# Context sums and q copied out of PSUM by ScalarE, x normalised by GpSimd: a transformer block on one core

## The edit

Two kinds of copies out of PSUM change their engine: the context sums (`cps` to `craw`, twice a batch, 128x512) and, from batch 1 on, q with its bias (`misc` to `qc`, 128x512). ScalarE does them in place of VectorE, each ahead of the exponentials of its odd slot. The normalisation of x (four operations on 128x128 tiles) goes from VectorE's slot 2 to GpSimd, from batch 2 on, behind the first split of maxima of the iteration and ahead of the masking of the context.

```diff
--- before.py
+++ after.py
@@ -720,6 +720,11 @@
                 elif kind == "xnT":
                     gate(act, ready["v"], b)
                     nc.scalar.copy(xnT[:, :], misc[:, :]).then_inc(taken[kind], 1)
+                elif kind == "q":
+                    if b > 0:
+                        gate(act, s_qp, 3 * b)
+                        nc.scalar.activation(qc[:, :], misc[:, :], ACT.Identity,
+                                             bias=bqs[:, 0:1]).then_inc(taken[kind], 1)
                 elif kind == "xqT":
                     gate(act, ready["up"], TT * b)
                     nc.scalar.copy(xqT[:, :], misc[:, :]).then_inc(taken[kind], 1)
@@ -734,6 +739,13 @@
                     n = FCH[k][1]
                     nc.scalar.copy(hT[0:n, k, :], hidden_place(b, k)[0:n, :]).then_inc(taken[kind], 1)
 
+            def copy_context(b, gp):
+                act.wait_ge(s_pv, 16 * b + 8 * gp + 8)
+                if gp == 0:
+                    gate(act, s_cm, 2 * b)
+                    gate(act, s_dsum, 16 * 2 * b)
+                nc.scalar.copy(craw[:, gp, :], cps[:, :]).then_inc(s_ctx, 1)
+
             def squash(u):
                 kind, b, k = u
                 act.wait_ge(taken["gate"], nth(u))
@@ -758,7 +770,12 @@
                     if "C" in st and (n % 2 == 0 or ended(i, n)):
                         exponential(i, 2 * n)
                         exponential(i, 2 * n + 1)
-                    if n in us and us[n][0] in ("mT", "xnT", "xqT", "gate", "up", "hT"):
+                    if "O" in st and n == 1:
+                        copy_context(i - 1, 1)
+                    if "C" in st and n == 17:
+                        copy_context(i, 0)
+                    if n in us and (us[n][0] in ("mT", "xnT", "xqT", "gate", "up", "hT")
+                                    or us[n][0] == "q" and us[n][1] > 0):
                         take(us[n])
                         if us[n][0] == "gate":
                             squash(us[n])
@@ -859,7 +876,6 @@
                 normalise(1, 1)
 
             def normalise(b, par):
-                gate(dve, ready["xqT"], b - 1)
                 for t in range(TT):
                     r = bass.ds(TT * b + t, 1)
                     last = nc.vector.tensor_scalar(xn[:, par, t:t + 1, :], x_all[:, r, :],
@@ -881,17 +897,12 @@
 
             def take(u):
                 kind, b, k = u
-                if kind not in ("q", "qrot", "k", "v", "gate", "out"):
+                if kind not in ("q", "qrot", "k", "v", "gate", "out") or kind == "q" and b > 0:
                     return
                 dve.wait_ge(s_tanh if kind == "gate" else ready[kind], nth(u))
                 if kind == "q":
-                    gate(dve, s_qp, 3 * b)
-                    if b == 0:
-                        nc.vector.scalar_tensor_tensor(qc[:, :], misc[:, :], bqs[:, 0:1], rq[:, 0, :],
-                                                       ALU.add, ALU.mult).then_inc(taken[kind], 1)
-                    else:
-                        nc.vector.tensor_scalar(qc[:, :], misc[:, :], bqs[:, 0:1], 1.0,
-                                                ALU.add, ALU.mult).then_inc(taken[kind], 1)
+                    nc.vector.scalar_tensor_tensor(qc[:, :], misc[:, :], bqs[:, 0:1], rq[:, 0, :],
+                                                   ALU.add, ALU.mult).then_inc(taken[kind], 1)
                 elif kind == "qrot":
                     nc.vector.scalar_tensor_tensor(qs[:, :], bank(kind, b)[:, :], bqs[:, 1:2], rq[:, 1, :],
                                                    ALU.add, ALU.mult).then_inc(taken[kind], 1)
@@ -935,13 +946,6 @@
                                                 ALU.subtract).then_inc(s_qr1, 1)
                         dve.wait_ge(s_qr1, j + 1)
 
-            def copy_context(b, gp):
-                dve.wait_ge(s_pv, 16 * b + 8 * gp + 8)
-                if gp == 0:
-                    gate(dve, s_cm, 2 * b)
-                    gate(dve, s_dsum, 16 * 2 * b)
-                nc.vector.tensor_copy(craw[:, gp, :], cps[:, :]).then_inc(s_ctx, 1)
-
             def invert_first(b):
 
                 dve.wait_ge(s_dsum, 16 * (2 * b + 1))
@@ -1011,10 +1015,6 @@
                     pair = SLOTS * i + n - 1 + LAG
                     if n % 2 == 0 and 0 <= pair < NB * SLOTS:
                         maximum(pair // SLOTS, pair % SLOTS)
-                    if "O" in st and n == 1:
-                        copy_context(i - 1, 1)
-                    if "C" in st and n == 17:
-                        copy_context(i, 0)
                     if n % 2 and n in us and us[n][0] != "gate":
                         take(us[n])
                     if n % 2 and 0 <= pair < NB * SLOTS:
@@ -1040,8 +1040,8 @@
                         statistics(range(first, min(first + 2, NB * TT)))
                     if i == ROOT_BATCH and n in ROOT_SLOTS:
                         root_step(ROOT_SLOTS.index(n))
-                    if n == 2 and "A" in st and i != -1:
-                        normalise(i + 2, par)
+                    if n == 2 and i == -2:
+                        normalise(0, 0)
                     if n == 5 and "O" in st and i < NB:
                         invert_sums(i - 1)
                     if n == 5 and i == NB:
@@ -1174,9 +1174,25 @@
                 pool.wait_ge(s_rep, 16 * (b + 1))
                 nc.gpsimd.tensor_tensor(ctxn[:, :], ctxn[:, :], rep[:, :], ALU.mult).then_inc(s_ctxn, 1)
 
+            def normalise(b, par):
+
+                pool.wait_ge(ready["xqT"], b - 1)
+                if b < EARLY:
+                    pool.wait_ge(s_rstd, 3)
+                else:
+                    pool.wait_ge(s_root, ROOT_STEPS)
+                for t in range(TT):
+                    r = bass.ds(TT * b + t, 1)
+                    last = nc.gpsimd.tensor_scalar(xn[:, par, t:t + 1, :], x_all[:, r, :],
+                                                   mv_all[:, r, 0], rstd_all[:, r],
+                                                   ALU.subtract, ALU.mult)
+                last.then_inc(s_xn, 1)
+
             def body(i, par, st):
                 if "C" in st:
                     split_max(i, 1)
+                if "A" in st:
+                    normalise(i + 2, par)
                 if "O" in st:
                     mask_context(i - 1, 1)
                 if "B" in st:
```

## The computation

```python
def reference(x, ...):
    xn = layernorm(x)                       # over 128 features
    return x + attention(xn) + ffn(xn)

def attention(xn):
    q, k, v = xn @ Wq.T + bq, xn @ Wk.T + bk, xn @ Wv.T + bv
    q, k = q * cos + rotate_half(q) * sin, k * cos + rotate_half(k) * sin
    probs = softmax(q k^T / sqrt(8))        # 16 heads, 512 x 512 each
    return (probs @ v) @ Wo.T + bo

def ffn(xn):                                # 352 hidden features
    h = silu(fp4(xn) @ fp4(w_gate).T) * (fp4(xn) @ fp4(w_up).T)
    return fp4(h) @ fp4(w_down).T
```

## Where the time went without the edit

| | |
|---|---|
| median of three runs | 1012.2 us (1010.65 to 1012.51) |
| profiled execution, its own time | 1011.87 us |
| its span | 1010.1 us |
| TensorE matmul, busy | 975.5 us (97%) |
| VectorE, busy | 866.0 us (86%) |
| ScalarE, busy | 701.2 us (69%) |
| GpSimd, busy | 646.5 us (64%) |
| chain of work that ended last | PE 76%, DVE 16%, ACT 3%, issue 3%, DMA 1% |

### One profiled run, no edit

The page is one execution under the profiler, slowest core; times in us unless marked ns, Lnnn a source line. Parts: engine busy times, 40 slices in busy tenths (PEclk is TensorE's granted clock), DMA queues, the critical chain, the costliest instruction groups (busy, mean ns, idle before and its releaser), DMA issues.

```text
span 1010.1 us, 17044 instructions
## 1 busy us (share of the span) xinstructions
PE 975.5 (97%) x5699; PEld 368.6 (36%) x5699; DVE 866.0 (86%) x1237; ACT 701.2 (69%) x1371; POOL 646.5 (64%) x936
## 2 busy tenths in 40 slices
PE   3899999999999999999999999999999999999998
PEld 1232333343333434333343433434333343433334
DVE  7889998989989798988979899898888979789772
ACT  1267776767777676776767677676777767677784
POOL 5658485584857758486584847749485685847344
PEclk7589999999999999999999999999999999999999
DMA  5520111102011120211112011120201212010001
GB/s 167 154 86 23 60 30 58 57 30 71 23 52 57 45 69 19 69 31 58 57 39 71 19 50 56 50 65 29 72 17 58 58 45 66 22 62 24 12 15 34
DMA packets 41178, 52.44 MB, mean 52 GB/s; under 512 B 19073, under 2 KB 25858, under 8 KB 41090
## 3 DMA queue, kind: packets, MB, share of 16 engines
q1 hardware_dynamic: 40466, 50.45, 15.9%
q10 hardware_dynamic: 624, 0.89, 0.3%
HBM read 33.53 MB, written 12.57 MB: 46 GB/s over the span
## 4 chain that ended last, share of the span: by engine, by line
PE 76%; DVE 16%; ACT 3%; issue 3%; DMA 1%; POOL 0%; ACTq 0%; DVEq 0%; SPq 0%; POOLq 0%
PE cps L616 21%; PE scT L604 18%; PE sc L591 16%; DVE negm L879 10%; PE misc L558 6%; PE misc L580 5%; PE misc L566 2%; ACT probs L747 2%; PE misc L528 2%; PE misc L571 1%; DVE hst L971 1%; DVE gt L915 1%; DVE hmag L830 1%; PE misc L522 1%; ACT xnT L722 1%
## 5 line engine op out<-in xcount | busy, mean ns | idle before, releaser
L879 DVE TENSOR_REDUCE negm<-sc 128x2 f32<-128x1024 f32 x512 | 608.1, 1215 | 104.4 <-PE sc L591 98.0
L747 ACT ACTIVATE probs<-scT 128x512 f32<-128x512 f32 x996 | 541.5, 595 | 198.2 <-PE scT L604 192.7
L604 PE MATMUL scT<-Q,K 75*128 75x512 bf16 x996 | 382.4, 384 | 3.6 <-ACT probs L747 2.5
L591 PE MATMUL sc<-K,Q 72*128 72x512 bf16 x1024 | 355.9, 387 | 8.2 <-DVE negm L879 5.9
L616 PE MATMUL cps<-probs,V 128*32 128x512 f32 x2048 | 273.6, 606 | 0.5 <-ACT probs L747 0.5
L604 PEld LDWEIGHTS scT<-Q,K 75*128 75x128 bf16 x996 | 97.3, 98 | 262.3 <-ACT probs L747 189.9
L591 PEld LDWEIGHTS sc<-K,Q 72*128 72x128 bf16 x1024 | 100.3, 99 | 96.5 <-DVE negm L879 31.4
L1134 POOL TENSOR_TENSOR hh<-gt,up 128x352 f32<-128x352 f32 x64 | 58.7, 927 | 60.9 <-DVE gt L915 54.0
L1123 POOL TENSOR_TENSOR hh<-hh,hmag 128x704 f32<-128x704 f32 x32 | 53.8, 1682 | 52.1 <-DVE hmag L834 51.9
L1085 POOL TENSOR_SCALAR mp<-negm 128x16 bf16<-128x16 f32 x64 | 18.5, 289 | 93.1 <-DVE negm L879 93.1
L616 PEld LDWEIGHTS cps<-probs,V 128*32 128x32 f32 x2048 | 40.3, 108 | 91.2 <-ACT probs L747 56.4
(11 more groups left out here) (142 smaller groups left out, 1023.7 us busy)
## 6 DMA issues: line engine op xcount, KB each, us to landing
Q<-q_scr SPq DMA_DIRECT2D x64, 288.0 KB
q_scr<-qp SPq DMA_DIRECT2D x48, 128.0 KB, 1.7
K<-k_scr SPq DMA_DIRECT2D x90, 48.0 KB
x_all<-x SPq DMA_DIRECT2D x16, 256.0 KB, 7.1
rep<-d_scr SPq DMA_DIRECT2D x16, 256.0 KB, 3.4
out<-ob SPq DMA_DIRECT2D x16, 256.0 KB, 2.0
qs<-qc SPq DMA_DIRECT2D x15, 160.0 KB, 2.3
k_scr<-kp SPq DMA_DIRECT2D x48, 32.0 KB
```

Source lines behind the costliest of these rows:

```text
L591: nc.tensor.matmul(sc[:, q % NS, :], Q[0:KC, par, h, t * P:t * P + P], K[0:KC, par, h // GH, :], start=True, stop=True).then_inc(s_sc, 1)
L604: nc.tensor.matmul(transposed(b, e), K[0:KM, par, g, c * P:c * P + P], Q[0:KM, par, GH * g + j, :], start=True, stop=True).then_inc(s_scT, 1)
L747: nc.scalar.activation(probs[:, e % NP, :], transposed(b, e), ACT.Exp, scale=SCALE).then_inc(s_exp, 1)
L879: nc.vector.tensor_reduce(negm[:, g, col:col + 2], sc[:, q % NS:q % NS + 2, :], AX.X, ALU.max, negate=True).then_inc(s_max, 1)
```

## Expected

The prediction took TensorE, busy 97% of the span, to bound the kernel. Two context copies at about 0.2 us each made 0.4 us times 16 batches, 6.4 us, giving 1018 us, range 1010 to 1024.

## Measured

The kernel now needs 0.57% more time.

| | before | after |
|---|---|---|
| median | 1012.2 us | 1017.71 us (1016.73 to 1018.49) |
| profiled execution: span | 1010.1 us | 1016.6 us |
| VectorE busy | 866.0 us | 831.6 us |
| ScalarE busy | 701.2 us | 725.6 us |
| GpSimd busy | 646.5 us | 686.8 us |

The ratio of after to before is 1.0057, 95% interval 1.0043 to 1.0072: slower by about 5.8 us (the medians differ by 5.5 us). VectorE's busy time fell by 34 us, and the time grew all the same. The mean granted TensorE clock over the span was 0.979 of full speed.

The account below looks back on a forecast made before the run.

Parts of the forecast that it names:

- TensorE is the limit, and stands still only briefly: Whole span: TensorE busy 97%, about 60 us a batch, waiting briefly for a score buffer and at the copy of v.
- The context copy in slot 17 costs TensorE about 0.2 us, the one in slot 1 the same: ScalarE, slots 17 and 1: copy of 0.59 us starts the exponential about 0.25 us later; TensorE loses about 0.2 us each.
- The q copy delays an exponential too, but the stretch behind VectorE hides it: q copy on ScalarE: it delays an exponential, but the VectorE stretch that follows hides this; no time added.
- Taking the q copy off VectorE does not let it reach the copy of v sooner: VectorE before the copy of v: its stretch starts with the scores at 552.82, so removing the q copy gains nothing.
- The normalisation on GpSimd has no price: GpSimd ahead of its first product: it waits 3.83 us there, so the moved normalisation was given no price.
- The sum, 0.4 us times 16, 6.4 us: Whole kernel: loss of 0.4 us a batch from the two context copies, times 16 batches, 6.4 us slower.
- The strongest way to the other side: Copy of v: VectorE, lighter by about 3 us a batch, frees TensorE, 0.5 us times 16, about 1004 us; faster 0.14.

## Afterwards

### Why the time grew as it was forecast

The main cause: each of the two context copies stands on ScalarE ahead of exponentials that were ready to start at about the same time as the copy. The exponentials start 0.2 us later, give their score buffer back later, and TensorE, which is the limit, waits. That is 0.2 us twice a batch, and the kernel took 1017.71 us against 1012.2 us, a ratio of 1.0057. It was shown from three sides. With the two copies alone on ScalarE, and nothing else changed, the kernel took 1018.07 us against 1011.56 us. With the whole change except those copies it took 1010.44 us. With the whole change, but the copies one place further back in ScalarE's list, behind the pair of exponentials, it took 1011.13 us: there the copy delays only exponentials whose buffers TensorE asks for later.

Point by point:

- **TensorE is the limit, and stands still only briefly.** Right as far as the runs show. TensorE makes a set of eight context products sixteen times a batch; a step is the time from the start of one set to the start of the next. Of the sixteen steps of a batch twelve kept their length, and the four others moved by 0.2 to 0.4 us.
- **The context copy in slot 17 costs TensorE about 0.2 us, the one in slot 1 the same.** Right in the mechanism and in the size, the size partly by luck: the steps grew from 3.48 to 3.68 us and from 3.47 to 3.68 us, but the two parts of the estimate were off and nearly cancelled. It had the exponential start 0.25 us later, as if a copy of 0.59 us held it up for its whole length; the exponential started 0.48 us after the start of the copy, and so only 0.19 us later than before. And it allowed some 0.08 us between the end of an exponential and TensorE's use of the buffer as room; there was none, since TensorE's weight load waited 0.31 us for an exponential there before the change and 0.51 us after it. TensorE lost the whole 0.2 us.
- **The q copy delays an exponential too, but the stretch behind VectorE hides it.** Right. This stretch is VectorE's work from a maximum of scores to its copy of v out of `misc`, which the weights of the next gate product wait for. The step with the q product grew by 0.36 us (4.43 to 4.79), and the one with the gate behind v shrank by 0.38 us (4.14 to 3.76). TensorE comes later to the place where it waited for VectorE, and its products wait there no more; their weights still wait 0.16 us, in place of 0.54 us. The copy itself was priced too low: 0.593 us was taken, it needs 0.687 us. That did not reach the sum, since the whole delay was given back.
- **Taking the q copy off VectorE does not let it reach the copy of v sooner.** Right: with the copy cut to one column on VectorE, and put on no other engine, the step with the gate behind v was 4.12 us (4.14 us before) and the kernel took 1010.58 us. VectorE's stretch begins with scores that TensorE has yet to make: with the short copy VectorE waited 0.65 us for them. So the 0.38 us in the kernel after are no gain from a lighter VectorE: the delay of TensorE swallows the wait.
- **The normalisation on GpSimd has no price.** Right in its effect, but never worked out, and no run moved it alone; with it and the q copy moved together the kernel took 1010.44 us. It takes 0.79 us an operation and 3.12 us a batch, and went into a wait of 3.83 us; after it, GpSimd waits 0.93 us for the same input. GpSimd's timeline after:

```profile
537.45 3.12 POOL L1186 TENSOR_SCALAR xn<-x_all,mv_all,rstd_all 128x128 f32<-128x128 f32 x4
...
542.75 0.93 POOL L1134 TENSOR_TENSOR hh<-gt,up 128x352 f32<-128x352 f32 x1 [0.93 <-DVE gt L926]
```

- **The sum, 0.4 us times 16, 6.4 us.** Measured 0.39 us a steady batch, 6.0 us from the first set of context products to the last, and a ratio of 1.0057, about 5.8 us. The sum counted 16 batches; in the last one the step with the copy of slot 17 did not grow (3.26 us before, 3.25 us after).
- **The strongest way to the other side: a lighter VectorE frees TensorE at the copy of v, and ScalarE takes the copies in its idle time.** Did not come about, for two reasons. ScalarE is idle 30% of the span, but the idle time ahead of these copies is the wait for the very scores whose exponentials stand behind them. And the work that left VectorE lay outside the stretch for which TensorE waits, which starts only when the scores come.

The Trainium skill, page "Perfetto Trace Analysis", section "Optimizing Scalar/DVE Operations", holds that if DVE is saturated, offloading work to Scalar or GPSIMD may make sense. Here VectorE was 86% busy, and its busy time fell by 34 us with no gain, so the condition was not met. The same page, section "Optimization Strategy", advises finding the gaps of the engine that one optimises for and what blocks it there. The trace agrees: TensorE's short waits for an exponential, 0.31 us before the change and 0.51 us after it, show where the time went, and the busy shares of VectorE and ScalarE do not.

### What to carry to other kernels

Before work moves to an engine with idle time, look at what stands behind it in that engine's list and who waits for that: a copy ahead of an exponential cost 0.2 us each time, and the same copy behind the pair of exponentials cost nothing, because TensorE asked later for what it then delayed. A share of the chain is not a gain to be had: VectorE's share fell from 16% to 6%, and only 0.38 us a batch came back at the end of its stretch. A delay was free where the engine that suffered it would have waited a little later anyway, and a ruler of recurring work (here, the sets of context products) shows both the loss and the place where it is given back.

### What the runs showed of the hardware

- A ScalarE copy out of PSUM with a bias per partition took 0.687 us, a plain one of the same 128x512 took 0.586 us. The Trainium skill, page "ScalarE: Activation LUTs", section "What ACT_TABLE_LOAD costs", gives about 93 ns for each operand that points to one value per partition; the 0.101 us between the two rows are close to it, though the rows also differ in the operation (ACTIVATE and COPY).
- On ScalarE the next operation started before the row of the last one ended: the exponential behind the 0.586 us context copy started 0.48 us after the start of the copy, and four exponentials of 0.596 us each took 2.17 us together. The delay that an operation causes is read from the starts, not from its length.
- The normalisation of a 128x128 tile took 0.790 us on GpSimd and 0.356 us on VectorE.
- In the kernel after, an operation of VectorE on 128x44 values took 1.26 us where the same one in the kernel before took 0.17 us. It began beside an operation of GpSimd and ended with it (timeline of after):

```profile
518.07 1.26 POOL L1105 TENSOR_TENSOR qs<-qc,qs 128x512 f32<-128x512 f32 x1
518.11 1.26 DVE L842 TENSOR_SCALAR hst<-hst 128x44 f32<-128x44 f32 x1
519.41 0.43 DVE L980 RECIPROCAL hst<-hst 128x44 f32<-128x44 f32 x1
...
523.99 2.36 DVE L895 TENSOR_REDUCE negm<-sc 128x2 f32<-128x1024 f32 x2 [1.95 <-PE sc L591]
```

  The mean of that line rose from 182 to 637 ns over its 32 instances (median 286 ns, longest 1280 ns), about 15 us of VectorE's time. Here none of it shows in TensorE's steps, since VectorE waits for scores 1.95 us a little later. Nor is it the cause of the loss: with the two context copies alone on ScalarE the mean was 271 ns, and the kernel took 1018.07 us all the same. The Trainium skill, page "SBUF — State Buffer", section "SBUF: two separate sides", describes a pair of ports shared by the two as an exclusive lock: of a GpSimd operation and a VectorE operation in a two-port mode or with two SBUF inputs, the one that starts first holds the pair for its whole instruction and the other blocks. The ends, at 519.33 for GpSimd and 519.37 for VectorE, fit that. That it is this pair of ports was not tried. With the copies behind the exponentials the same line had a mean of 221 ns, so it hangs on how the two engines happen to meet.
